# Zero-framed queries in PSUM, a gate mask added by TensorE, and a first norm centred ahead of its residual sum

## The edit

- The queries are written by TensorE straight into the inside of a zeroed 20x20 frame in PSUM (VectorE zeroes it at the start), and the convolution reads them there. The copy of the queries to SBUF comes after each group's convolution. The query products start with the first half of `xn`.
- The block mask goes onto the normed offsets before GELU, beside the wait for the root; the mask product after GELU is gone.
- The gate's mask is a matmul that adds a large negative number to the gate's logits; the factor 0.5 goes into the copy of `xn_tok`, and VectorE forms (tanh + 1) times the samples. GpSimd's `gate` and `gate_m` are gone, and its `w_smp` comes two instructions earlier. `woblk` waits until `off_n_ready`.
- The left window of group 1 is turned before the key product, and each half's key product stands directly before its own last windows. The first exponential comes before the copies of `v`.
- The first norm's centring is in the matrices: `wo_c` (centred output weights) and `center_c` for the residual. ScalarE squares from PSUM with EPS as a 33rd element. The uncentred `vo` is kept for the output, where TensorE adds it and the residual. GpSimd's `x1_mean` is gone.
- 8 more DMAs load x in the order (batch, channel) x image, and one more loads the new constants.
- The counts of matmuls on zeros are lower at ten of the waits.

```diff
-    "xn_ready": 45, "off_ready": 28, "off_blk_ready": 34, "hat_rel_ready": 8, "w_smp_ready": 24, "xs_ready": 14,
-    "d_prob_ready": 32, "prob_copied": 3, "t1_ready": 46, "t1_copied": 7, "t2_ready": 50,
-    "picked_ready": 35, "pooled_ready": 9, "hidden_ready": 3, "out2_ready": 15,
+    "xn_ready": 45, "off_ready": 22, "off_blk_ready": 28, "w_smp_ready": 20, "xs_ready": 8,
+    "d_prob_ready": 12, "prob_copied": 3, "t1_ready": 20, "t1_copied": 7, "t2_ready": 12,
+    "picked_ready": 16, "pooled_ready": 9, "hidden_ready": 3, "out2_ready": 15,
...
+    put("shut", -SHUT / GC * (p[:, None] // GC != p[None, :] // GC))
+    put("center_c", np.eye(P) - (p[:, None] // C == p[None, :] // C) / C)
...
-        q_ps = [bank(2 + g, M) for g in range(G)]
+        qpad_ps = [bank(2 + g, PADIMG * PADIMG).rearrange("p (y x) -> p y x", y=PADIMG) for g in range(G)]
+        q_ps = [qpad_ps[g][:, PAD:PAD + IMG, PAD:PAD + IMG] for g in range(G)]
...
             load_const(2)
+            load_const(3)
             sp.dma_start(w1_sb[:, :, :], w1_in).then_inc(w1_loaded, 16)
+            for t in range(NT):
+                for b in range(B4):
+                    sp.dma_start(x_nat[C * b:C * b + C, t, :],
+                                 x_in[:, GC * (B4 * t + b):GC * (B4 * t + b) + GC, :]).then_inc(x_nat_loaded, 16)
...
# GpSimd
+            pool.wait_ge(off_n_ready, 1)
             for g in range(G):
                 blocks(woblk[:, g].unsqueeze(1), wkvo[:, 2, g].unsqueeze(1), 1, C).then_inc(wkvo_ready, 1)
...
             link(nc.gpsimd.tensor_scalar(tap_prev[:, :, :], dist[:, :, :], -1.0, 0.0, ALU.mult, ALU.max))
+            pool.wait_ge(hat_smp_ready, 1)
+            for h in range(NHALF):
+                nc.gpsimd.tensor_tensor(w_smp[:, h], hat_smp[:, h], hat_smp[:, 2], ALU.mult).then_inc(w_smp_ready, 1)
             link(nc.gpsimd.tensor_tensor(tap_both[:, :, :], tap_next[:, :, :], tap_prev[:, :, :], ALU.add))
             nc.gpsimd.tensor_scalar(tap_here[:, :, :], tap_both[:, :, :], -1.0, 1.0, ALU.mult,
                                     ALU.add).then_inc(taps_ready, 1)
-            (w_smp here)
-            link(nc.gpsimd.tensor_scalar(gate[:, :], half_tanh[:, :], 0.5, 0.5, ALU.mult, ALU.add))
-            for g in range(G):
-                nc.gpsimd.tensor_tensor(
-                    gate_m[:, g], gate[:, :].rearrange("p (g b n) -> p g b n", g=G, b=B)[:, g],
-                    same_b.unsqueeze(2).to_broadcast([P, B, N]), ALU.mult).then_inc(gate_m_ready, 1)
...
+            for g in range(G):
+                blocks(woblk_c[:, g].unsqueeze(1), wo_c[:, g].unsqueeze(1), 1, C).then_inc(wkvo_ready, 1)
...
-            for h in range(NHALF):
-                nc.gpsimd.tensor_tensor(x1_mean[:, h], x1[:, h], ln_c[:, 0, h], ALU.subtract).then_inc(mean_ready, 1)
# ScalarE
-            for g in range(G):
-                act.wait_ge(q_done, g + 1)
-                nc.scalar.activation(qpad[:, g, PAD:PAD + IMG, PAD:PAD + IMG],
-                                     q_ps[g].rearrange("p (y x) -> p y x", y=IMG), ACT.Copy).then_inc(qpad_copied, 1)
-            for g in range(G):
-                nc.scalar.activation(q_sb[:, g], q_ps[g], ACT.Copy).then_inc(q_copied, 1)
+            def copy_q(g):
+                act.wait_ge(off_ready, g + 1)
+                nc.scalar.activation(q_sb[:, g].rearrange("p (y x) -> p y x", y=IMG), q_ps[g],
+                                     ACT.Copy).then_inc(q_copied, 1)
...
-            nc.scalar.activation(off_act[:, :], off_n[:, :], ACT.Gelu).then_inc(off_act_ready, 1)
+            nc.scalar.activation(off_blk[:, :, :, :], off_nblk[:, :, :, :], ACT.Gelu).then_inc(off_blk_ready, 1)
+            copy_q(1)
...
             for h in range(NHALF):
-                act.wait_ge(ln_c_ready, h + 1)
-                nc.scalar.activation(ln_sq[:, 0, h], ln_c[:, 0, h], ACT.Square).then_inc(ln_sq_ready, 1)
-                nc.scalar.activation(x1[:, h].rearrange("p b c -> p (b c)"), att_ps[h], ACT.Copy).then_inc(x1_copied, 1)
+                act.wait_ge(att_done, h + 1)
+                centred = att_ps[h].rearrange("p (b c) -> p b c", b=B)
+                nc.scalar.activation(ln_sq[:, h, :, 0:C], centred, ACT.Square,
+                                     scale=float(C) ** -0.5).then_inc(ln_sq_ready, 1)
+                nc.scalar.activation(ln_c[:, 0, h], centred, ACT.Copy).then_inc(ln_c_ready, 1)
# TensorE
             for g in range(G):
                 for gi in range(G):
-                    last = mm(q_ps[g], wblk[:, 0, gi, g].rearrange("p b o -> p (b o)"), xn[:, gi],
-                              start=(gi == 0), stop=(gi == G - 1))
+                    pe.wait_ge(xn_ready, gi + 1)
+                    last = mm(q_ps[g], wblk[:, 0, gi, g].rearrange("p b o -> p (b o)"),
+                              xn[:, gi].rearrange("p (y x) -> p y x", y=IMG), start=(gi == 0), stop=(gi == G - 1))
...
+            mm(off_ps[2].rearrange("p (g b n) -> p g b n", g=G, b=B), const("shut"),
+               same_b.unsqueeze(1).unsqueeze(3).to_broadcast([P, G, B, N]), start=True, stop=False)
...
+            pe.wait_ge(part_ready[1], 1)
+            for h in range(NHALF):
+                turn_on(left, 1, h)
             pe.wait_ge(k_ready, HG)
             for h in range(NHALF):
                 (key product of half h)
-            for h in range(NHALF):
-                pe.wait_ge(part_ready[1], 1)
-                turn_on(left, 1, h)
                 (right 1, here 0, here 1 of half h, then logits_done)
...
-                    mm(att_ps[h]..., x_sb[:, g, h * P:(h + 1) * P], ident, ...)
+                    mm(att_ps[h][:, P * t:P * t + P], x_nat[:, t, h * P:(h + 1) * P], const("center_c"),
+                       start=(t == 0), stop=False, skip_group_check=True)
...
+            for outputs, blk in ((voc_ps, woblk_c), (vo_ps, woblk)):
                 (four products each, then vo_done)
...
+            for t in range(NT):
+                for g in range(G):
+                    mm(y_ps[t].rearrange("p (h m) -> p h m", h=NHALF), vo[:, g, t], prob_t[:, :, g, t],
+                       start=(g == 0), stop=False, skip_group_check=True)
...
+            for t in range(NT):
+                mm(y_ps[t], ident, x_nat[:, t], start=False, stop=False, skip_group_check=True)
# VectorE
+            nc.vector.memset(ps[:, 1024:2048], 0.0).then_inc(qpad_zeroed, 1)
...
-            tt(off_blk[:, :, :, :],
-               off_act[:, :].rearrange("p (g n) -> p g n", g=G).unsqueeze(2).to_broadcast([P, G, B, N]),
-               same_b.unsqueeze(1).unsqueeze(3).to_broadcast([P, G, B, N]), ALU.mult).then_inc(off_blk_ready, 1)
+            (off_w times same_b while the root is awaited, then times off_rstd, 256 columns)
...
-            tt(xs[:, :, :], xs_ps, gate_m[:, :, :, :].rearrange("p g b n -> p g (b n)"), ALU.mult).then_inc(xs_ready, 1)
+            stt(out=xs[:, :, :].rearrange("p g n -> p (g n)"), in0=half_tanh[:, :], scalar=1.0,
+                in1=xs_ps.rearrange("p g n -> p (g n)"), op0=ALU.add, op1=ALU.mult).then_inc(xs_ready, 1)
...
-            for h in range(NHALF):
-                dve.wait_ge(att_done, h + 1)
-                result = att_ps[h].rearrange("p (b c) -> p b c", b=B)
-                link(reduce(ln_sum[:, 0, h], result, AX.X, ALU.add))
-                stt(out=ln_c[:, 0, h], in0=by_token(ln_sum[:, 0, h]), scalar=-1.0 / C, in1=result, op0=ALU.mult,
-                    op1=ALU.add).then_inc(ln_c_ready, 1)
```

More of the change, by code:

```diff
@@ L49 @@
 TAKEN = -3e38
+SHUT = 2.0 ** 40
 def columns(*widths):
@@ L65 @@
     ("ident", P), ("center", P), ("avg", P),
-    ("same_b4", NT * B), ("minus_b4", B4), ("row_b", B), ("row_slot", E4), ("frac_x", IMG), ("steps", MAXSHIFT))
-CONST_CUTS = (0, CONST_COLS["ident"][0], CONST_COLS["same_b4"][0], NCONST)
+    ("same_b4", NT * B), ("minus_b4", B4), ("row_b", B), ("row_slot", E4), ("frac_x", IMG), ("steps", MAXSHIFT),
+    ("shut", P), ("center_c", P))
+CONST_CUTS = (0, CONST_COLS["ident"][0], CONST_COLS["same_b4"][0], CONST_COLS["shut"][0], NCONST)
 WEIGHT_COLS, NWEIGHT = columns(
@@ L177, in build @@
         off_std = sb("off_std", [P, G * N])
[L178 to L181, removed]
+        off_rstd = sb("off_rstd", [P, G, N])
+        off_w = sb("off_w", [P, G, N])
+        off_wblk = sb("off_wblk", [P, G, B, N])
+        off_nblk = sb("off_nblk", [P, G, B, N])
         off_blk = sb("off_blk", [P, G, B, N])
@@ L186, in build @@
         half_tanh = sb("half_tanh", [P, G * B * N])
-        gate = sb("gate", [P, G * B * N])
-        gate_m = sb("gate_m", [P, G, B, N])
         points = sb("points", [P, 2, G * B * N])
@@ L226, in build @@
         prob_t = sb("prob_t", [P, NHALF, G, NT, P])
-        x1 = sb("x1", [P, NHALF, B, C])
+        x_nat = sb("x_nat", [P, NT, M])
+        wo_sum = sb("wo_sum", [P, G])
+        wo_c = sb("wo_c", [P, G, C])
+        woblk_c = sb("woblk_c", [P, G, B, C])
+        vo_c = sb("vo_c", [P, G, NT, B4 * C])
         x2 = sb("x2", [P, NHALF, B, C])
```

(132 more changed lines are left out.)

10 lines of the change are left out of this document (2 added, 8 removed).

## The program it belongs to

```python
xn = _gn(x)                                    # per channel over the image
q = conv1x1(xn, wq)
off = conv(q.reshape(B*G, gc, H, W), w_dw, stride 4, padding 2, depthwise 5x5)
off = gelu(off / sqrt(var(off over gc) + EPS) * ln_w)
off = einsum('oi,bihw->bohw', w_off, off)      # 3 rows: y, x, gate
pos = tanh(off[:, :2]) / 4 + ref_points
xs = grid_sample(xn, pos) * sigmoid(off[:, 2])
k, v = conv1x1(xs, wk), conv1x1(xs, wv)
attn = softmax(q.k * scale + grid_sample(rpe, disp))
x = x + conv1x1(attn.v, wo)
t = to_tokens(x)
t = t + attn_ref(_ln_t(t))                     # norm over 32 channels, exp, weighted sum
t = t + ffn_ref(_ln_t(t), ...)                 # 16 experts, top 8 of 256 tokens each
return from_tokens(t)
```

## The kernel as it stood

| | |
|---|---|
| median of 3 runs | 71.64 us (71.33 to 71.88) |
| profiled execution: own time, span | 71.58 us, 69.5 us |
| granted TensorE clock, mean | 0.968 |
| busy: PE, PEld, DVE, ACT, POOL | 58.6, 49.4, 39.1, 34.6, 23.0 us |
| matmuls on zeros (L636) | 353 records, 24.3 us |
| chain that ended last, by engine | PE 43%, DVE 20%, POOL 12%, ACT 12%, issue 5%, DMA 4% |
| the eight convolution products (L942), shortest, median, longest | 249, 338, 693 ns |
| granted clock in 13.5 to 15.4, 15.4 to 17.0, 17.0 to 18.2 us | 0.60, 0.50, 0.88 |
| granted clock from 18.2 to 60 us | 1.00 |
| offset products (L668), 4 pieces on the chain at 15.74 us | 1.76 us |
| query products (L645), 4 pieces on the chain at 6.10 us | 1.12 us |

### Its profile

One profiled execution on the slowest core, in us unless ns is written; L12 is line 12 of the kernel. 1 busy time (PEld: TensorE's weight loads), 2 busy tenths in 40 slices (PEclk: granted clock), 3 DMA queues, 4 the chain that ended last, 5 costly groups with the idle time before them and its releaser, 6 DMA issues.

```text
span 69.5 us, 1673 instructions
## 1 busy us (share of the span) xinstructions
PE 58.6 (84%) x699; PEld 49.4 (71%) x699; DVE 39.1 (56%) x94; ACT 34.6 (50%) x71; POOL 23.0 (33%) x47
## 2 busy tenths in 40 slices
PE   4984971899999599999999996968999896899850
PEld 4974861795778498899897995643389485898620
DVE  0094599221649969239790685279987617330620
ACT  0710540562999804002897189499498828301020
POOL 6030999500478999400060000613000590000000
PEclk9999999955999999999999999999999999999997
DMA  0699300000000000000000000000000000000004
GB/s 0 211 187 240 100 0 0 0 9 0 0 0 9 0 0 0 0 0 0 0 9 0 0 5 5 0 9 0 0 0 0 0 0 9 0 0 0 0 0 151
DMA packets 3511, 1.64 MB, mean 24 GB/s; under 512 B 2608, under 2 KB 3376, under 8 KB 3504
## 3 DMA queue, kind: packets, MB, share of 16 engines
q1 hardware_dynamic: 1008, 0.97, 5.3%
q10 hardware_dynamic: 2496, 0.57, 3.8%
HBM read 1.28 MB, written 0.26 MB: 22 GB/s over the span
## 4 chain that ended last, share of the span: by engine, by line
PE 43%; DVE 20%; POOL 12%; ACT 12%; issue 5%; DMA 4%; DVEq 0%; ACTq 0%; POOLq 0%
PE ps L636 8%; DVE taps L942 4%; DMA x_sb<-x_rows 4%; PE ps L714 3%; ACT e_tok L588 3%; PE ps L807 3%; PE ps L668 3%; PE ps L733 2%; POOL w_smp L457 2%; PE ps L791 2%; ACT L501 2%; POOL right L362 2%; PE ps L755 2%; DVE off L944 2%; PE ps L903 2%
## 5 line engine op out<-in xcount | busy, mean ns | idle before, releaser
L636 PE MATMUL ps<-zeros 128*128 128x128 bf16 x353 | 24.3, 230 | 1.0 <-DVE zeros L920 1.0
L636 PEld LDWEIGHTS ps<-zeros 128*128 128x128 bf16 x353 | 22.7, 104 | 1.8 <-DVE zeros L920 1.0
L501 ACT ACT_TABLE_LOAD x8 | 10.3, 1283 | 1.8 <-PEq L1124 1.6
L560 ACT ACTIVATE kv<-ps,cst 128x256 f32<-128x256 f32 x4 | 1.7, 470 | 7.6 <-PE ps L707 7.6
L588 ACT ACTIVATE e_tok<-ps,cst 128x1024 f32<-128x1024 f32 (+1 forms) x5 | 4.4, 941 | 1.1 <-PE ps L800 0.9
L478 POOL TENSOR_TENSOR x_mean<-x,ln_c 128x256 f32<-128x256 f32 x2 | 1.4, 722 | 8.0 <-DVE t_t L1030 8.0
L942 DVE TENSOR_TENSOR taps<-qpad,wts 128x100 f32<-128x100 f32 x8 | 3.0, 435 | 1.8 <-ACT qpad L513 1.8
L1037 DVE TENSOR_REDUCE e_sum<-e_tok 128x4 f32<-128x1024 f32 x3 | 3.6, 1216 | 0.4 <-ACT e_tok L588 0.3
L971 DVE COPY_PREDICATED ps<-over,ps 128x608 f32<-128x608 uint32 (+1 forms) x4 | 3.1, 777 | 0.8 <-PE ps L686 0.7
L807 PE MATMUL ps<-e_tok,t 128*32 128x256 f32 x32 | 3.1, 385 | 0.2 <-ACT e_tok L588 0.2
L367 POOL TENSOR_TENSOR d_prob<-d_exp,d_rec 128x512 f32<-128x512 f32 x1 | 1.1, 1058 | 6.5 <-DVE d_rec L1006 6.5
(11 more groups left out here) (173 smaller groups left out, 119.1 us busy)
## 6 DMA issues: line engine op xcount, KB each, us to landing
w_sb<-weight ACTq DMA_DIRECT2D x1, 256.0 KB, 6.7
w_sb<-weight SPq DMA_DIRECT2D x1, 256.0 KB, 5.2
wts<-weights SPq DMA_DIRECT2D x1, 192.5 KB, 4.4
cst<-shape_consts SPq DMA_DIRECT2D x1, 192.0 KB, 3.5
x_sb<-x_rows SPq DMA_DIRECT2D x1, 128.0 KB, 2.7
x_sb<-x_rows ACTq DMA_DIRECT2D x1, 128.0 KB, 2.9
y<-y_sb SPq DMA_DIRECT2D x1, 128.0 KB, 1.7
y<-y_sb ACTq DMA_DIRECT2D x1, 128.0 KB, 1.7
```

What stands on the lines that cost most here:

```text
L501: nc.scalar.activation(warm[:, n:n + 1], zeros[:, 0:1], func)
L636: mm(bank(n_bank, P), zeros[:, :], zeros[:, :], start=True, stop=True)
```

## On the chip

| | before | after |
|---|---|---|
| median of 4 executions (lowest to highest) | 71.64 us (71.33 to 71.88) | 65.44 us (65.16 to 65.60) |
| profiled execution: own time, span | 71.58, 69.5 us | 65.60, 63.8 us |
| granted TensorE clock, mean | 0.968 | 1.00 |
| matmuls on zeros, records | 353 | 220 |

A ratio and its interval are estimated from the single executions and can differ a little from the quotient of the medians.

What follows compares the result with a forecast made beforehand. The prediction took a chain of short handovers between engines to bound the kernel. Its terms, 1.0 + 0.5 + 0.3 + 1.5 + 0.5 + 0.1 = 3.9 us, led from 71.64 to 67.7 us, range 66.3 to 69.6.

Steps and rivals of the forecast that it cites:

- The front: Front: framing copy gone about 0.4, query products starting on half of xn 0.3, mask product after GELU gone 0.3; together 1.0 us.
- I count 0.5 of a possible 1.1: Convolution, second group's four products (2.07 us): reading the queries from PSUM may free them of what slows them; 0.5 us.
- The clock: Offset products: if TensorE idles less before the offsets, the half-clock stretch may go; 0.3 of a possible 0.6 us.
- The middle: Gate and gate_m off GpSimd's chain (1.0 us counts), key product reordered, v products and copies giving part back; 1.5 us.
- The first norm: First norm: two sums and two centrings leave VectorE; 0.5 us, limited by the Exp table load behind the roots.
- The end: End of the kernel: cheaper transposes bring 0.1 us.
- The other side of the forecast: Behind the logits: fewer matmuls on zeros drop the clock to 0.50, kernel 72.6 us; slower by over 1% given 0.05.

## Looking back

### Why the prediction was right on the side and wrong on the size

The forecast was 67.7 us, with a range of 66.3 to 69.6; the kernel took 65.44 us against 71.64, ratio 0.913. The main cause of the gain is the convolution's input moved from SBUF to PSUM. It does three things: it saves the framing copy (0.48 us), it frees VectorE's products from waiting for GpSimd (1.48 us in that stretch), and through the shorter wait it keeps TensorE at full clock (0.82 us), 2.8 us of the 6.2. With that part alone undone (the queries framed by ScalarE in SBUF again) the changed kernel took 69.58 us, 4.1 more. That is over the 2.8, because in the changed kernel GpSimd's `rpe_blk` falls beside the first four products, which then took 1.68 us as well.

- The front was forecast at 1.0 us for the framing copy, the earlier start of the query products and the mask product behind GELU, and gained 0.64 + 0.33 = 0.97. The sum was right, partly by luck. From the start of the query products to the convolution the time fell from 1.62 to 1.14 us, 0.48 where 0.4 was counted; the query products began only 0.16 us earlier (5.94 instead of 6.10), where 0.3 was counted, as the weights landed at 4.72 us and VectorE then built a weight block until 5.17; the last stretch gained 0.33 for 0.3.
- **The step that failed most:** "I count 0.5 of a possible 1.1" for the convolution products. The stretch from the first product to TensorE's use of the result gained 1.48 us, 1.3 at the second four products (2.07 to 0.76 us) and 0.2 at the first four (0.95 to 0.77). The prediction saw 2.07 us for four products of 0.25 us but did not ask what ran beside them; and "a possible 1.1" was too low, as four products in a row take 0.77 us and not four times 0.25. The runs answered. In the kernel before with GpSimd's weight products held back, four took 0.77 us with the frame still in SBUF. In the changed kernel with GpSimd's weight products moved beside the convolution, they kept 0.25 us each from PSUM. In the changed kernel with the frame in SBUF, they took 1.68 and 2.13 us. So a VectorE product of two SBUF inputs waits for a GpSimd product that reads SBUF, and one with an input in PSUM doesn't. The Trainium skill's page "SBUF — State Buffer", section "Who interferes with whom", states that a VectorE instruction with two SBUF inputs contends with a GpSimd instruction that reads SBUF, and that one with at most one SBUF input outside the 2-port modes doesn't; the traces agree: with the frame in SBUF the median product took 499 ns beside GpSimd's products and 252 ns with them held back.
- The clock was forecast at "0.3 of a possible 0.6"; from the first offset product to the tanh 0.82 us was gained. It should have been taken whole, as a consequence of the step above. TensorE had idled 1.85 us ahead of the offset norm, and the clock was at 0.50 to 0.60 from 13.5 to 17.0 us behind it; with the change the idle is 0.21 us and the clock 1.00. With nothing but 33 more matmuls on zeros there, the kernel before stayed at 1.00 in that stretch, which took 1.54 us instead of 2.37, and the kernel went from 71.67 to 70.84 us. That run shows the price: 0.8 us.
- The middle was forecast at 1.5 us for the gate taken off GpSimd and the reordered key product, less what extra products give back. 1.49 arrived at the first softmax maximum, and 0.38 was given back before attention: 1.1 net. The forecast counted eight more products of `v`; they are four more, which show as eight records. With them TensorE's products of `v` take 2.05 us on the chain instead of 1.16, and 12 matmuls on zeros follow. So the transposes of the probabilities began at 31.82 us, 0.81 after GpSimd had the first half ready (31.01); in the kernel before they began 0.07 us after it. The gate alone, put back on GpSimd, made the way to the softmax maximum 0.82 us longer (12.14 instead of 11.32 us from the tanh of the x offsets) and the kernel 1.1 us. That the reordered key product brought the rest of the 1.49 was only read from the traces; no run isolates it.
- The first norm was forecast at 0.5 us, "limited by the Exp table load behind the roots". It gained 1.03, twice that. With the centring put back on VectorE the stage took 5.12 us instead of 4.14. The limit was named wrongly: the load starts where the second root ends, so it moves forward with all that is taken out ahead of the roots. It began 0.98 us ahead of the tokens' turning in the kernel before (41.77 and 42.75 us) and 0.97 us ahead in the changed one (36.37 and 37.34), and took 1.28 us in both.
- The end was forecast at 0.1 us for the cheaper transposes and gained 0.29, all of it there: from the turning of the gating weights to the experts' pooled inputs it took 2.26 us instead of 2.56. Some 0.3 us came outside the span, which the sum had no term for: own time less span is 2.1 us before and 1.8 after. It was 2.0 to 2.1 again with the gate put back and with the frame put back into SBUF, and 1.8 with the centring put back; no run tells why.
- The other side of the forecast, a clock that falls behind the logits for want of matmuls on zeros (72.6 us), did not come: the mean clock was 0.999 to 1.00 in all four executions. With the centring put back, TensorE idled 2.0 us ahead of the tokens, and in the profiled execution (70.84 us) the clock was 0.84 from 40 to 60 us; two other executions of that same kernel kept 0.996 and 0.997, so no run shows that such an idle is enough. Nor do the fewer matmuls on zeros look like a gain by themselves: at waits where they were cut, TensorE stood idle behind them in the kernel before (1.85 us ahead of the offset norm, 0.86 of the sampling, 0.58 of the tokens' turning, 0.80 of the gating weights' turning). No run changed them alone in the changed kernel.

Misses by size: 1.0 at the convolution, 0.5 at the clock, 0.5 at the norm, 0.2 at the end and 0.3 outside, less 0.4 in the middle, make 2.1 of the 2.3 us between forecast and result.

### What to carry to other kernels

When equal instructions of one group differ by a factor of two (249 to 693 ns here), look up what the other engines do at that time before pricing the group: if VectorE multiplies two SBUF tensors beside GpSimd, keep one input in PSUM or move GpSimd's work. A wait that such a stall lengthens is paid twice where TensorE idles through it, so price the clock with the stall and not beside it. When a wait grows again, read the granted clock behind it; here 33 more matmuls on zeros in such a wait were worth 0.8 us.

### What the runs showed of the hardware that was not expected

- VectorE's product can wait for a whole GpSimd instruction: 1108 ns for a product of 248 ns, beside a `rpe_blk` of 1.10 us. Beside GpSimd's smaller products, of 0.62 us, the longest were 693 ns. VectorE's sum over the same products, with one SBUF input, took 0.57 us in every run, whatever GpSimd did. GpSimd loses too, but less: one of its block products took 0.75 us beside VectorE's products instead of 0.62.
- The clock of one program differs from one execution to the next: the kernel before took 70.74 to 70.95 us at a mean clock of 1.00 in five executions and 71.50 to 71.80 at 0.968 to 0.976 in eleven. The profiled one, at 0.968, had 0.60 and 0.50 in 13.5 to 17.0 us, behind its 1.85 us of idle TensorE; a mean of 1.00 leaves no room for such a stretch.
